# Second attention of a two-layer transformer kernel: layer norm, denominators and stage borders in another order

## What was changed

Inside PC, on VectorE: all layer-norm moments of the next x are taken in step 0, their variance in step 1 behind the rotation, three of the four normalised tiles in step 3 (a V unit) and the fourth in step 4; splits and normalisations of steps 7, 8, 12 and 13 move behind the step's unit. On ScalarE the denominators are copied in step t = 1 behind the exponentials rather than in t = 2 ahead of them. GpSimd's rstd moves from step 3 to step 2. At the border PB to PC the first rotary sums go to VectorE and the wait for the memset constants moves to the first transpose of maxima. At the border PC to PD VectorE sums two of the four heads of the last group, and the first two up-products of PD are issued around the last denominators. In PB the output GELU of a sequence runs between the first hidden GELUs of the next. The diff, cut:

```diff
@@ GpSimd, c_body
+                def sum_last(t):
+                    heads = slice(0, 2)
+                    done = 6 * (KC * n + KC - 1)
+                    if t == 1:
+                        pool.wait_ge(c_sum, KC * n + KC - 1)
+                    pool.wait_ge(c_exp, 2 * STEPS * n + 2 * (TT * (KC - 1) + t) + 1)
+                    if t > 1:
+                        pool.wait_ge(c_s01, done + t - 1)
+                    pool.tensor_tensor(SUMB[:, heads], PT[:, 0, heads] if t == 1 else SUMB[:, heads], PT[:, t, heads], ALU.add).then_inc(c_s01, 1)
...
                 if first:
-                    for i in range(2):
-                        rope(i, 0)
-                        rope(i, 1)
+                    for x in range(2):
+                        rope(1, x)
...
-                    if t in (2, 3):
+                    if c == 2:
+                        rstd(seq(*nxt))
+                    if t in (2, 3) and last and g == KC - 1:
+                        sum_last(t - 1)
+                    elif t in (2, 3):
                         sum_probs(g, t - 1, 0)
                         sum_probs(g, t - 1, 1)
-                    if c == 3:
-                        rstd(seq(*nxt))
-                sum_probs(KC - 1, 3, 0)
-                sum_probs(KC - 1, 3, 1)
                 if last:
+                    sum_last(3)
                     add_residual(phase, n)
+                else:
+                    sum_probs(KC - 1, 3, 0)
+                    sum_probs(KC - 1, 3, 1)
@@ VectorE, c_body (its sum_last(t) does heads 2 and 3, with c_s01_dve)
+                def rope_first(x):
+                    dve.wait_ge(c_shuf, x + 1)
+                    dve.tensor_tensor(ROT[x], ROT[x], SIN_T, ALU.mult).then_inc(c_rsin, 1)
+                    dve.wait_ge(c_rsin, x + 1)
+                    dve.tensor_tensor(QK[:, 0, x], QK[:, 0, x], ROT[x], ALU.add).then_inc(c_rope, 1)
...
                 if first:
                     rotate(0, 0, 7)
+                    rope_first(0)
                     rotate(0, 1, 6)
+                    rope_first(1)
                     rotate(1, 0, 7)
...
                     if c == 0:
                         if not first:
                             normalise(n - 1, 2)
-                        ln_moments(seq(*nxt), range(1))
-                    if c == 1:
-                        if not first:
-                            low(n - 1, 2)
-                        ln_moments(seq(*nxt), range(1, 2))
-                    if c == 2:
-                        ln_moments(seq(*nxt), range(2, TT))
-                        ln_variance(seq(*nxt))
+                        ln_moments(seq(*nxt), range(TT))
+                    if c == 1 and not first:
+                        low(n - 1, 2)
+                    if c == 3:
+                        ln_norm(seq(*nxt), range(3))
                     if c == 4:
-                        ln_norm(seq(*nxt))
+                        ln_norm(seq(*nxt), range(3, TT))
                         if not first:
                             normalise(n - 1, 3)
-                    if c == 7:
-                        split_x(seq(*nxt), range(2))
-                    if c == 8:
-                        normalise(n, 0)
-                        split_x(seq(*nxt), range(2, KC))
-                    if c == 12:
-                        normalise(n, 1)
-                    if c == 13:
-                        low(n, 1)
                     kind, i = UNITS[c]
                     if unit_used(c, first, last):
...
+                    if c == 1:
+                        ln_variance(seq(*nxt))
...
+                    if c == 7:
+                        split_x(seq(*nxt), range(2))
+                    if c == 8:
+                        split_x(seq(*nxt), range(2, KC))
+                        normalise(n, 0)
                     if c == 12:
+                        normalise(n, 1)
                         low(n, 0)
+                    if c == 13:
+                        low(n, 1)
...
                 if last:
+                    for t in range(1, TT):
+                        sum_last(t)
@@ ScalarE, mlp_body
+                    if phase == PD and first and j == 0:
+                        act.wait_ge(c_ol, KC * B)
...
+                    if phase == PD and first and j == 0:
+                        act.wait_ge(c_wo, TT * B)
                     act.activation(HH[j % 4], HID[j % 4], ACT.Identity).then_inc(m_hi[phase], 1)
+                    if phase == PB and not first and j < 2:
+                        branch_gelu(n - 1, range(2 * j, 2 * j + 2))
...
-                if phase == PB:
-                    for t in range(TT):
-                        act.wait_ge(tmp_rdy, TT * seq(phase, n) + t + 1)
-                        act.activation(TMP[PB][t], TMP[PB][t], ACT.Gelu).then_inc(b_gelu, 1)
+                if phase == PB and last:
+                    branch_gelu(n, range(TT))
@@ ScalarE, c_body
-                    if t == 2 and g > 0:
-                        evacuate_sums(n, g - 1, 2 * ring_pair(("D", g - 1)))
-                    elif t == 2 and not first:
-                        evacuate_sums(n - 1, KC - 1, 2 * ring_pair(("D", -1)))
                     exponential(c, 0)
                     exponential(c, 1)
+                    if t == 1 and g > 0:
+                        evacuate_sums(n, g - 1, 2 * ring_pair(("D", g - 1)))
+                    elif t == 1 and not first:
+                        evacuate_sums(n - 1, KC - 1, 2 * ring_pair(("D", -1)))
...
                     evacuate_o(n, KC - 1)
+                    normalised_hi(n, 2)
                     evacuate_sums(n, KC - 1, 7)
-                    normalised_hi(n, 2)
                     normalised_hi(n, 3)
@@ TensorE, mlp_body (up(j) becomes mlp_up(phase, n, j, first))
-                up(0)
+                begun = 2 if first and phase == PD else 0
+                if not begun:
+                    mlp_up(phase, n, 0, first)
                 for j in range(FC):
-                    if j + 1 < FC:
-                        up(j + 1)
+                    if begun <= j + 1 < FC:
+                        mlp_up(phase, n, j + 1, first)
                     down(j)
@@ TensorE, c_body
-                    pe.wait_ge(c_s01, 6 * (KC * n + g) + 6)
+                    if last and g == KC - 1 and n == B - 1:
+                        pe.wait_ge(c_s01, 6 * (KC * n + g) + 3)
+                        pe.wait_ge(c_s01_dve, 3)
+                    else:
+                        pe.wait_ge(c_s01, 6 * (KC * n + g) + 6)
...
                     pe.wait_ge(trig_evac, 2)
-                    pe.wait_ge(c_ones, 3)
                     unit(("Q", 0), range(KC), 7)
...
                     pe.wait_ge(c_max, 6)
+                    pe.wait_ge(c_ones, 3)
                     transpose_m(0, ring[8])
...
                     attend(n, STEPS - 1)
                     pe.wait_ge(tmp_rdy, TT * turn)
-                    denominators(n, KC - 1, 7)
-                    pe.wait_ge(c_exp, 2 * STEPS * (n + 1))
                     pe.wait_ge(c_max, 2 * STEPS * (n + 1))
                     pe.wait_ge(c_sev, KC * n + KC - 1)
+                    mlp_up(PD, 0, 0, True)
+                    denominators(n, KC - 1, 7)
+                    mlp_up(PD, 0, 1, True)
```

More of the change, by code:

```diff
@@ L78 @@
 STEPS = len(UNITS)
+X_STEPS = (5, 6)
 def ring_order():
@@ L88, in ring_order @@
             order.append(("D", g - 1))
-        if c in (5, 6):
-            order.append(("X", c - 5))
+        if c in X_STEPS:
+            order.append(("X", c - X_STEPS[0]))
         if t == TT - 1:
@@ L256, in build @@
         c_st, c_exp, c_s01 = sem("c_scores_T"), sem("c_exp"), sem("c_probs_summed")
+        c_s01_dve = sem("c_probs_summed_last")
         c_pv, c_oev, c_sum, c_sev = sem("c_attn"), sem("c_attn_evacuated"), sem("c_denominators"), sem("c_denominators_evacuated")
@@ L647, in ln_stats, with ln_norm @@
                 ln_variance(turn)
-            def ln_norm(turn):
+            def ln_norm(turn, tiles=range(TT)):
                 dve.wait_ge(ln_rstd, turn + 1)
-                for t in range(TT):
+                for t in tiles:
                     dve.tensor_scalar(XLN[:, t], XLN[:, t], MV[:, t, 0:1], RSTD[:, t:t + 1], ALU.subtract, ALU.mult).then_inc(ln_v, 1)
@@ L846, in low, with sum_last @@
                     dve.tensor_tensor(OTL[g], O[g % 2], OTH[g].bitcast(F32), ALU.subtract).then_inc(c_ol, 1)
+                def rope_first(x):
[3 more added lines that the diff above has]
+                    dve.tensor_tensor(QK[:, 0, x], QK[:, 0, x], ROT[x], ALU.add).then_inc(c_rope, 1)
+                def sum_last(t):
+                    heads = slice(2, 4)
+                    if t == 1:
+                        dve.wait_ge(c_sum, KC * n + KC - 1)
+                    dve.wait_ge(c_exp, 2 * STEPS * n + 2 * (TT * (KC - 1) + t) + 2)
+                    if t > 1:
+                        dve.wait_ge(c_s01_dve, t - 1)
```

(30 more changed lines are left out.)

## What the kernel has to compute

```python
# layer 0: one head of 512
h = _layernorm(x, ln1_g, ln1_b) * (1.0 + g1) + be1
Q = h @ Wq + bq; K = h @ Wk + bk; V = h @ Wv + bv
x = x + a1 * (softmax(Q @ K.T / sqrt(512)) @ V)
h = _layernorm(x, ln2_g, ln2_b) * (1.0 + g2) + be2
h = gelu(h @ W1 + b1); h = gelu(h @ W2 + b2)      # exact gelu, width 2048
x = x + a2 * h
# layer 1: 16 heads of 32, rotary positions
xn = layer_norm(x, norm1_g, norm1_b) * (1 + scale_msa) + shift_msa
q, k, v = heads(xn @ Wq), heads(xn @ Wk), heads(xn @ Wv)
q = q * cos + rotate_half(q) * sin
k = k * cos + rotate_half(k) * sin
out = softmax(q @ k.T * 32 ** -0.5) @ v
x = x + gate_msa * (merge(out) @ Wo)
xn = layer_norm(x, norm2_g, norm2_b) * (1 + scale_mlp) + shift_mlp
x = x + gate_mlp * (gelu(xn @ W1) @ W2)
```

## The kernel as it stood

| | before |
|---|---|
| time, median of 3 runs (us) | 3000.69 (3000.22 to 3006.84) |
| profiled execution, its own time (us) | 2997.23 |
| its span (us) | 2995.4 |
| TensorE matmul busy | 2855.5 us, 95% |
| VectorE busy | 1270.3 us, 42% |
| ScalarE busy | 950.4 us, 32% |
| GpSimd busy | 871.2 us, 29% |
| mean granted TensorE clock | 0.989 |

### Its profile

How to read it: one execution, slowest core, us unless ns; L and a number is a source line. 1 busy time by engine, 2 the same in 40 slices (tenths; PEclk the granted TensorE clock), 3 DMA queues, 4 the chain that set the end, 5 groups by cost and what they waited for, 6 DMA issues and landing times.

```text
span 2995.4 us, 38774 instructions
## 1 busy us (share of the span) xinstructions
PE 2855.5 (95%) x14525; PEld 2024.9 (68%) x14525; DVE 1270.3 (42%) x1910; ACT 950.4 (32%) x1415; POOL 871.2 (29%) x521
## 2 busy tenths in 40 slices
PE   7999999999999999988999999999979999999998
PEld 5888887788888888743444444444437888888887
DVE  5444544532222222455666566666664222122121
ACT  1232232233323333324333433334342222222221
POOL 0010000011101111056676767676771000000000
PEclk9999999999999999999999999999999999999999
DMA  5312113411011111110011010110114110111100
GB/s 201 134 46 91 46 46 119 141 53 46 8 38 46 46 46 49 53 46 26 9 57 39 25 53 11 53 57 7 57 54 131 67 46 2 44 46 46 46 32 15
DMA packets 107148, 162.72 MB, mean 54 GB/s; under 512 B 17488, under 2 KB 34104, under 8 KB 107080
## 3 DMA queue, kind: packets, MB, share of 16 engines
q1 hardware_dynamic: 107080, 161.80, 15.8%
HBM read 127.62 MB, written 33.88 MB: 54 GB/s over the span
## 4 chain that ended last, share of the span: by engine, by line
PE 85%; DVE 6%; issue 4%; ACT 2%; DMA 1%; POOL 1%; SPq 0%; DVEq 0%; ACTq 0%; POOLq 0%
PE psum L1096 24%; PE psum L1098 22%; PE psum L1097 22%; PE psum L1366 4%; PE psum L1355 4%; PE psum L1383 3%; PE psum L1148 2%; DVE work L652 1%; DVE row_max_heads L814 1%; PE psum L1369 1%; PE psum L1390 1%; DVE pe_operands L758 1%; PE psum L1120 1%; ACT work L937 1%; ACT pe_operands L995 0%
## 5 line engine op out<-in xcount | busy, mean ns | idle before, releaser
L1096 PE MATMUL psum<-pe_operands 128*128 128x512 f32 x3200 | 1290.1, 403 | 60.0 <-DVE work L804 26.6
L1098 PE MATMUL psum<-pe_operands 128*128 128x512 f32 x3200 | 1253.1, 392 | 0.0
L1097 PE MATMUL psum<-pe_operands 128*128 128x512 f32 x3200 | 1252.5, 391 | 0.0
L1096 PEld LDWEIGHTS psum<-pe_operands 128*128 128x128 f32 x3200 | 603.2, 188 | 359.2 <-issue 151.4
L1098 PEld LDWEIGHTS psum<-pe_operands 128*128 128x128 f32 x3200 | 603.2, 189 | 130.1
L1097 PEld LDWEIGHTS psum<-pe_operands 128*128 128x128 f32 x3200 | 604.5, 189 | 114.7
L758 DVE TENSOR_TENSOR pe_operands<-work,pe_operands 128x512 fp32r<-128x512 f32 x256 | 187.6, 733 | 1012.8 <-ACT pe_operands L995 1012.8
L814 DVE TENSOR_REDUCE row_max_heads<-psum 128x2 f32<-128x1024 f32 x256 | 300.5, 1215 | 229.7 <-PE psum L1355 229.5
L1047 ACT ACTIVATE probabilities_T<-psum 128x1024 f32<-128x1024 f32 x256 | 248.3, 1023 | 460.1 <-PE psum L1369 435.4
L490 POOL TENSOR_TENSOR work<-work 128x512 f32<-128x512 f32 x128 | 170.8, 1353 | 736.2 <-DVE work L785 403.5
L519 POOL TENSOR_TENSOR probability_sums<-probability_sums,probabilities_T 128x1024 f32<-128x1024 f32 x128 | 307.2, 2428 | 9.1 <-ACT probabilities_T L1047 9.1
(11 more groups left out here) (96 smaller groups left out, 1735.8 us busy)
## 6 DMA issues: line engine op xcount, KB each, us to landing
work<-in_x SPq DMA_DIRECT2D x16, 1024.0 KB, 6.6
work<-x_after_a SPq DMA_DIRECT2D x16, 1024.0 KB, 6.8
weight_stage<-in_W SPq DMA_DIRECT2D x64, 256.0 KB, 3.1
work<-x_after_b SPq DMA_DIRECT2D x16, 1024.0 KB, 5.7
work<-x_after_c SPq DMA_DIRECT2D x16, 1024.0 KB, 5.7
conditioning_weights<-in_Wc SPq DMA_DIRECT2D x6, 2048.0 KB, 12.5
work<-gates SPq DMA_DIRECT2D x32, 256.0 KB, 6.2
x_after_a<-work SPq DMA_DIRECT2D x8, 1024.0 KB, 4.3
```

The source lines that it names most:

```text
L1096: pe.matmul(out, xh, wh, start=start, stop=False)
L1097: pe.matmul(out, xh, wl, start=False, stop=False)
L1098: return pe.matmul(out, xl, wh, start=False, stop=stop)
```

## Measured

New time over old: 1.0076, so slower.

The changed kernel takes 3022.52 us (median of 4 runs, 3022.12 to 3025.62) against 3000.45 us before (4 runs, 2998.01 to 3006.84): ratio 1.0076, 95% interval [1.0063, 1.0089].

| stretch | before (us) | after (us) | difference |
|---|---|---|---|
| start of the program to step 0 of the second attention | 1300.47 | 1293.02 | -7.5 |
| step 0 to the last product with V | 945.15 | 982.45 | +37.3 |
| from there to the end | 749.8 | 748.3 | -1.5 |

The account below looks back on a forecast made before the run. TensorE was taken to bound the second attention, busy 864.45 of 930 us. Gains of 32 + 2 + 9 + 4 + 7 + 3.8 = 58 us gave 2943 us, set at 2947 us for overlap, range 2924 to 2974 us.

Parts of the forecast that it names:

- Work on VectorE is the same; it must fit the slack of step 3: Second attention: three layer-norm tiles leave the rotation of step 4, one of about 1.24 us stays; all moves 32 us.
- Splits, normalisations and variance moved behind the rotations: Second attention: this work also stops delaying rotations; counted within 4 us a sequence, 32 us in all.
- Copying the denominators a step earlier: Second attention: the copy one step earlier frees the denominators' bank sooner, 2 us.
- Entrance and first MLP: Attention entrance: constant wait goes, first rotations no longer queue behind GpSimd, 9 us; first MLP: shorter split wait, 4 us.
- Exit: Attention's end: VectorE takes three of GpSimd's six sum passes, some 7 us; two MLP products fill the gap, net 3.8 us.
- The way named for a slower outcome: Step 3's layer norm waits for GpSimd's rstd, holding row maxima; 9 us lost in each of eight sequences, 3015 us; slower 0.03.

## Afterwards

### Why the prediction was wrong

Forecast was 2947 us, faster by some 54; measured is 3022.5 us, slower by 22. The main cause: a layer-norm tile or a split on VectorE lasts about as long as a GpSimd sum that runs beside it (2.4 to 2.6 us, where a tile without the sums took 0.53 us), and the change put such passes directly in front of the row maxima for which TensorE waits. That wait grew from 9.0 to 70.9 us, and behind its longest ones TensorE's clock fell besides. The splits of steps 7 and 8 behind the unit, with the normalisation of step 8, cost 27 us (with them alone put back ahead of it the kernel took 2995.7 us), and the layer norm in its new place 7 to 10 us (with the norm alone put back 3015.5 us; with both back 2986.0 us). That GpSimd is a necessary part of it is shown by cutting its sums to 32 of 512 columns in both kernels: then the change was 5 us faster, 2958.9 against 2963.9 us, and a sequence inside the attention 1.0 us longer instead of 5.1.

- **The step that failed first: "Work on VectorE is the same; it must fit the slack of step 3", at about 1.24 us a tile, counted at 32 us with the moved splits.** 1.24 us was a mean over tiles that partly ran beside GpSimd (four in 4.95 us). In step 3 GpSimd runs four sums in a row, and three tiles took 7.69 us there; the mean over the steady steps of the attention was 2.15 us. VectorE was busy 51 us longer over the span (1270.3 to 1321.4) with 7 instructions more. Step 4 grew from 6.53 to 11.48 us. That is 4.95 us, against 0.86 us that step 3 gave and 3.35 us that step 5 gave (11.77 us with the norm alone put back, 8.42 us with it moved). In waits alone this is about even, 3.30 us in step 4 against 0.81 and 2.70 us with the norm put back. What tips it is TensorE's clock behind the wait of step 4: a granted clock of 0.85 over the step in all six middle sequences (1.00 in the kernel before), where with the norm put back step 5 had 0.87 in two of them and 1.00 in four. The prediction counted the clock only as something that a shorter wait could give back.
- **Splits, normalisations and variance moved behind the rotations, in the same 32 us.** Ahead of a unit's rotation or gating they filled time in which VectorE waits for the unit's last product; two splits took 3.5 us there in step 7 and steps 8 and 9 stayed at 7.4 us. Behind it they hold up the next maxima, and by the ring of three pairs the second half of a step's transposed scores goes into the pair that the first maxima of this step free. Steps 8 and 9 grew to 10.46 and 8.67 us. The wait for the rotation (26.6 us) went, and that for the maxima took its place. Nothing in the prediction asked which wait the moved work would feed.
- **Copying the denominators a step earlier, counted at 2 us:** the bank did come free sooner, and the size was too small for that part. In the kernel before, ten waits of the scores with no releaser named made 15.6 us together; one of them, 1.86 us, ended at 1706.54 us, just behind ScalarE's copy of the denominators (1705.84 to 1706.43). They fell to 0.9 us, and step 5 is 1.9 us shorter in both kernels that have the copy early and the norm at its old place. As much is lost in steps 13 and 14, which are 1.2 us longer each, with the normalisation and low part of VectorE behind the unit. Put ahead of it again they cost more (step 14 at 9.88 us), since the low part then waits for ScalarE behind the new copy. No run put the copy alone back, so how much of the loss in steps 13 and 14 belongs to it stays open.
- **Entrance and first MLP, counted at 13 us:** 7.5 us came. The first split of the attention starts 4.3 us earlier (1264.21 to 1259.94), the first scores 9.0 us earlier (1283.87 to 1274.89), and step 0 7.5 us earlier. The wait for the constant (6.8 us) went, but the first scores now wait 4.1 us for VectorE's rotary sum, where they waited 2.8 us for GpSimd's. The waits for the split in the MLPs fell by 1.9 us (11.9 to 10.0), where 4 us were counted. No run took these parts one by one.
- **Exit, counted at 10.8 us:** 1.5 us came. GpSimd's six passes were read as time in which TensorE waits; in fact TensorE worked up to the last product with V, apart from waits of about 1 us, and its wait for the sums was 5.9 us. VectorE's three passes, meant to take half of them, stood in its program behind the reciprocal of the group before, which waited 4.56 us for a DMA (4.68 us at the same place in the kernel before), as the timeline of the kernel after shows:

```profile
2275.54 0.25 DVE L852 RECIPROCAL denominators_inv<-denominators 128x16 f32<-128x16 f32 x1 [4.56 <-DMA denominators<-work]
2275.71 2.30 DVE L879 TENSOR_TENSOR probability_sums<-probabilities_T 128x1024 f32<-128x1024 f32 x1
2278.12 2.55 DVE L879 TENSOR_TENSOR probability_sums<-probability_sums,probabilities_T 128x1024 f32<-128x1024 f32 x2
...
2280.82 1.06 PE L1441 MATMUL psum<-probability_sums,ones 128*32 128x512 f32 x8 [1.32 <-DVE probability_sums L879]
...
2299.53 0.79 PE L1141 MATMUL psum<-pe_operands 128*128 128x512 f32 x1 [3.21 <-DVE pe_operands L774]
```

  From the start of the last product with V to the denominators it is 5.35 us now (2275.47 to 2280.82) and was 6.98 us. The two up-products were hidden, but the first down-product then waits 3.21 us for its split, where 1.7 us were estimated for an evacuation.
- **The way named for a slower outcome** came near in time (3015 us) by luck. It was right that held row maxima would do it, but not by GpSimd's rstd: in one middle sequence of the changed kernel rstd ended at 1681.39, 7.2 us before the tiles of step 3 began. The tiles themselves were long, and most of the loss came from the splits.

### What to carry to other kernels

Before moving a pass into another engine's gap, read how long that same pass takes beside what runs at the new place: a mean over both cases hides it, and the shortest and longest duration of the group (533 and 2598 ns for the layer-norm tiles of the kernel before) tell at once. Then ask who waits for the engine at the new place: work ahead of an operation that waits for TensorE anyway can be free, while the same work right behind it delays whatever that engine owes next. A change in many parts is best timed part by part; here two parts lost 37 us and hid a gain of 13.6. And a wait can cost more than its length: here 3.30 us of waiting made a step 4.95 us longer.

### What the runs showed of the hardware

A small VectorE pass is stretched too. The negation of the maxima, 128 x 16 elements, takes 0.18 us when GpSimd is idle and 1.90 us at one place beside its sums, in the kernel after:

```profile
1755.07 9.41 POOL L532 TENSOR_TENSOR probability_sums<-probability_sums,probabilities_T 128x1024 f32<-128x1024 f32 x4
...
1755.59 1.90 DVE L836 TENSOR_SCALAR minus_max<-row_max_heads 128x16 fp32r<-128x16 f32 x1
...
2256.44 0.18 DVE L836 TENSOR_SCALAR minus_max<-row_max_heads 128x16 fp32r<-128x16 f32 x1
```

The moments of the layer norm were not stretched: in the kernel before two of them took 1.28 us at 1675.84, beside two GpSimd sums that ran from 1674.85 to 1679.56, and one alone took 0.68 us with GpSimd idle.
